# The mask's bias of layer 2's two attentions added on VectorE instead of GpSimd

## The edit

The add of the bias leaves GpSimd's `attention` and stands in VectorE's, between the multiplication by the mask and the maxima, with the same operands and semaphores; VectorE waits for its own add through `mbias`. The four order strings of the engines are rewritten for it: the letters of the 16 pieces drop out of GpSimd's, and VectorE's, ScalarE's and TensorE's are rearranged with as many letters of each stream as before. One of the four is shown, with the whole of the rest.

```diff
@@ TURNS, gpsimd (scalar, vector and tensor rearranged likewise)
-        "npppppppppppppppppnpppppppppppppppppMpMpppppppppppppMMpMppMpppMpppMpMppMppMMppMNMMNNNNNNMMNNNNNNNNMMMMNMNMMMMNNNNNMNNNNN"
+        "npppppppppppppppppppppppppppnpppppppMpMpppppppppppppMpMMppMppMpppppMpMMppMMpppNMMMNNNNNNMMNNNNNNNNNMNNMN"
...
@@ gpsimd
             def attention(g, a):
 
                 yield from norm(g, 3 + a)
-                for r4 in range(4):
-                    yield
-                    pool.wait_ge(*at(g, "mskd", 4 * a + r4 + 1))
-                    if a == 0:
-                        GT(pb[g][:, r4], pb[g][:, r4], selfb[:].unsqueeze(1).to_broadcast([P, 8, L]), ALU.add).then_inc(on(g, "mbias"), 1)
-                    else:
-                        s = pb[g][:, r4].rearrange("p (r h) k -> p r h k", r=PAIRS)
-                        GT(s, s, crossb[g][:].unsqueeze(2).to_broadcast([P, PAIRS, 4, L]), ALU.add).then_inc(on(g, "mbias"), 1)
...
@@ vector, attention(g, a)
                 for r4 in range(4):
                     yield
+                    dve.wait_ge(*at(g, "mskd", 4 * a + r4 + 1))
+                    if a == 0:
+                        V.tensor_tensor(pb[g][:, r4], pb[g][:, r4], selfb[:].unsqueeze(1).to_broadcast([P, 8, L]), ALU.add).then_inc(on(g, "mbias"), 1)
+                    else:
+                        s = pb[g][:, r4].rearrange("p (r h) k -> p r h k", r=PAIRS)
+                        V.tensor_tensor(s, s, crossb[g][:].unsqueeze(2).to_broadcast([P, PAIRS, 4, L]), ALU.add).then_inc(on(g, "mbias"), 1)
                     dve.wait_ge(*at(g, "mbias", 4 * a + r4 + 1))
                     V.tensor_reduce(mx[g][:, r4, :], pb[g][:, r4], AX, ALU.max).then_inc(vec_step, 1)
```

More of the change, by code:

```diff
@@ L166 @@
     scalar=(
-        "fqfeeeweeeqteeeeeetweeqtyeeeeetewyeeqeeteeeewteyeteqeeeteetyweetqteeteeteetwtyeetMMqMtteeMeettMeeytweeMMtqMMeeMtetetteetwyeetteett"
-        "tyNNNMMNMNNNMNNMMNMMMMMNNMNMMMMMMNMNNMMNNNMMMMNNMMNNNNNNMNNMMNNMMNMMMMMNNNNNNMMNMNNNMNMNNMNNNNNNNMNMNMNN"
+        "fqfeeeeweeqteeeeeewteeqtyeeeteeewyeeqeeteeeetweyetqeeeeteetyweetqteeteeteetwtyeetMMqMtteeMeettMteeyweeMMMqtMeetteeMtteteyweeetettt"
+        "tyNNNMMNMNNNMNNMMNMMMMNMNMNMMMMMMMNNNMMNNNMMMNNNMMMNNNNMNNNMMNNMMMMMNNNNNNNMMMMMNMNNNNMMNNNNNNNNNNMMNMNN"
     ),
     vector=(
-        "nnnnfqmmfmrfmwrmmttfqmrtmtmmrmttrmwtrmmtqrtmmtrnmmtmrntmnwtrmmtrtqmmxmrtmtrmmtrwmtnmtmrtmqttrmmtmrmtrwxMMMmmtMrqmmmrmmmrwrtmmtrqMM"
-        "mmrmmMMmrMMmrMxwmtmtrqmmMmrMmMMrMMMmMmMrMwtMMmmtMrMmmMrMMMMMMMxNNNMNNMNMNMNMNNMMMMNNNNMMNNMNNNNNNNNNMNNNNNNNMMMMNMNMMNNMMNNMMNNNMM"
-        "MNMNNMMMMMMMMMNNNNNNNMNNNMNNMMNNMNNMNMNNNNNMNNNNNMMNNMNMNMNMNMNMMNNMNNNNMNNMNNMNMNMNN"
+        "nnnnfqmmfmrmfrwmtmtrtqmmfrmmtmtmrrtwmtmtrqtmmtrnmmttmmnrwtmrmtrqtmxmmmrtmttrmwntrtmmmtnrmqtrmmttrmmtrxwMMMmmtMrqmmrmmrmmrwtmmtrMqM"
+        "mmrmmMMrMmMmrwxMtmtmrqmMmmMmrMMrMMmMmMMrMwtMMmtmMrMmmMrMMMMMMMxNNNMMNNNMNMNMNNMMMMNNNNMMNNMNNNNNNNNMNMNNNMNNNNMMNMNMMNNMMNNMMNNNMM"
+        "MNNNMMMMMMMMMMNNNNNNNMNNNMNNMMNNMNMMNNNNNNNNNNMNMNNNMMMNNMNMMMNMNNNNMMNNNNMNNNMNMNMNN"
     ),
     gpsimd=(
-        "npppppppppppppppppnpppppppppppppppppMpMpppppppppppppMMpMppMpppMpppMpMppMppMMppMNMMNNNNNNMMNNNNNNNNMMMMNMNMMMMNNNNNMNNNNN"
+        "npppppppppppppppppppppppppppnpppppppMpMpppppppppppppMpMMppMppMpppppMpMMppMMpppNMMMNNNNNNMMNNNNNNNNNMNNMN"
     ),
     tensor=(
-        "nfnfsfssfsftststtsvstvtstvtststvsttsvtvtssvttnvsvntssvtttstsvsttvtsvsttstvtvstvtsvvttsvtstvMMstMtMsvtstvststvstvtstvvtsvtstMvsMtMs"
-        "tMvtMvstMsMvtstMtsMvsMtMMtsMMttvvtsMtvsvMtstMMtMvvttvMvNNMNMNMNNMNMNNNMNNMMNMNNNMNMNNMNNNNMNNNMMMNMMNMMMMMNMNNNMMNMNMNMMNNNMMMMNNN"
-        "NNNNMMNNMMNNMNMNMNNNNNNNNMNNMMNMNMNNMNNMNNMNNNMMNN"
+        "nfnffsssfstsstttfstvstvstvtsststtvtsvtvtsvtstvnvsntssvtttstsvstvtvtstststvvtsvtstvttsvtvstvMMsMttMsvtsvtststvstvtsvtvtsvtstMvsMtMs"
+        "tMtMvsvMtstvMsMtsvtMstMMMttstMvvtMsMtvsMstvMMtMvtttvvMvNNMNMNMNNMNMNNNMNNMMNMNNNMNMNNMNNNNMNNNMMMNMMNMMMMMNMNNNMMNMNMNMNMNMMNNMMNN"
+        "NNNNMMNNMMNNMNMNMNNNNNNNNMNNMMNMNMMNMNNNNMNNNNMMNN"
     ),
```

## The program it belongs to

```python
def attention(q, k, v, mask):
    scores = jnp.einsum('bhqd,bhkd->bhqk', q, k) / jnp.sqrt(jnp.float32(HD))
    scores = scores * mask - 10000.0 * (1.0 - mask)
    probs = jax.nn.softmax(scores, axis=-1)
    return jnp.einsum('bhqk,bhkd->bhqd', probs, v)
...
ctx = merge_heads(attention(split_heads(q), split_heads(k), split_heads(v), ltor_mask))
...
ctx = merge_heads(attention(split_heads(q), split_heads(k), split_heads(v), cross_mask))
```

## The kernel as it stood

| | |
|---|---|
| time, median of 3 runs (range) | 385.55 us (385.05 to 402.33) |
| the profiled execution: its time, the span of its slowest core | 384.82 us, 383.0 us |
| granted TensorE clock of that core, mean | 0.956 |
| busy over the span: PE, DVE, ACT, POOL | 87%, 64%, 47%, 35% |
| busy from 195 to 383 us (188 us): PE, DVE, ACT, POOL | 159.8, 126.3, 76.5, 46.4 us |
| chain that ended last, share by engine: PE, DVE, ACT, POOL | 64%, 21%, 5%, 3% |

### One profiled run, no edit

How to read it: one execution, slowest core, us unless ns; L and a number is a source line. 1 busy time by engine, 2 the same in 40 slices (tenths; PEclk the granted TensorE clock), 3 DMA queues, 4 the chain that set the end, 5 groups by cost and what they waited for, 6 DMA issues and landing times.

```text
span 383.0 us, 6658 instructions; the slowest of 8 cores (379.8 to 383.0 us)
## 1 busy us (share of the span) xinstructions
PE 331.4 (87%) x2472; PEld 230.0 (60%) x2472; DVE 244.8 (64%) x552; ACT 178.4 (47%) x504; POOL 134.3 (35%) x136
## 2 busy tenths in 40 slices
PE   0999999998869999999768998468988798999993
PEld 0865565554435556775534787246666676778872
DVE  2347687784632654497975569986759956762544
ACT  1155665756255755763424323027145622733623
POOL 3123646534414264364932304470016602300000
PEclk9999999999986999999997899966999999999998
DMA  7999640000000000000000000000000000000001
GB/s 153 314 323 327 129 92 2 1 3 3 27 0 2 1 2 0 2 1 1 2 0 2 0 2 1 2 0 0 2 0 3 1 4 0 2 2 0 0 2 55
DMA packets 8145, 13.96 MB, mean 36 GB/s; under 512 B 3505, under 2 KB 7217, under 8 KB 7474
## 3 DMA queue, kind: packets, MB, share of 16 engines
q1 hardware_dynamic: 8114, 13.55, 12.4%
HBM read 13.02 MB, written 0.52 MB: 35 GB/s over the span
## 4 chain that ended last, share of the span: by engine, by line
PE 64%; DVE 21%; ACT 5%; issue 4%; POOL 3%; DMA 2%; SPq 0%; DVEq 0%; ACTq 0%; POOLq 0%
PE bank L583 8%; PE bank L602 7%; PE bank L691 7%; PE bank L618 7%; PE bank L707 6%; DVE av L1681 4%; PE bank L984 4%; PE bank L1009 4%; PE bank L555 2%; DVE nm L1514 2%; PE bank L567 2%; PE bank L673 2%; DMA fold_w<-in_wts_dram 2%; PE bank L957 2%; PE bank L719 2%
## 5 line engine op out<-in xcount | busy, mean ns | idle before, releaser
L1354 POOL TENSOR_TENSOR p<-p,rs 128x512 f32<-128x512 f32 x64 | 66.2, 1054 | 83.3 <-DVE rs L1521 83.3
L1114 ACT ACTIVATE p<-bank,nm 128x256 f32<-128x256 f32 x128 | 59.2, 474 | 48.4 <-DVE nm L1514 45.8
L1514 DVE TENSOR_REDUCE nm<-bank 128x2 f32<-128x512 f32 x64 | 42.1, 683 | 29.2 <-PE bank L583 29.1
L602 PE MATMUL bank<-wts,p 128*128 128x128 f32 x256 | 41.1, 287 | 9.6 <-POOL p L1354 4.8
L602 PEld LDWEIGHTS bank<-wts,p 128*128 128x128 f32 x256 | 28.1, 143 | 30.8 <-issue 15.6
L583 PE MATMUL bank<-c_d,q 64*128 64x256 f32 x256 | 38.1, 419 | 1.4 <-ACT p L1114 1.2
L618 PE MATMUL bank<-pt,v 128*64 128x256 f32 x256 | 36.2, 406 | 1.4 <-ACT pt L1128 0.8
L1371 POOL TENSOR_TENSOR rstd<-ve,nhalf 128x2 f32<-128x2 f32 x10 | 7.0, 703 | 75.2 <-DVE ve L1598 75.1
L583 PEld LDWEIGHTS bank<-c_d,q 64*128 64x128 f32 x256 | 24.1, 197 | 10.2 <-issue 7.8
L1528 DVE COPY pt<-bank 128x512 f32<-128x512 f32 x32 | 21.6, 684 | 11.1 <-PE bank L602 9.1
L1681 DVE TENSOR_TENSOR_SCAN av<-wsh,av 128x256 f32<-128x256 f32 x32 | 28.0, 915 | 0.0
(11 more groups left out here) (205 smaller groups left out, 616.4 us busy)
## 6 DMA issues: line engine op xcount, KB each, us to landing
wts<-in_wts_dram SPq DMA_DIRECT2D x4, 1856.0 KB, 20.7
x_d<-in_x_dram SPq DMA_DIRECT2D x4, 256.0 KB, 4.7
c_d<-in_ctx_dram SPq DMA_DIRECT2D x4, 256.0 KB, 6.8
wts<-in_wts_dram SPq DMA_DIRECT2D x1, 1024.0 KB, 12.1
fold_w<-in_wts_dram SPq DMA_DIRECT2D x2, 384.0 KB, 8.5
x_t<-in_x_dram SPq DMA_DIRECT2D x4, 128.0 KB, 6.0
sx<-in_ctx_dram SPq DMA_DIRECT2D x4, 128.0 KB, 13.3
out_dram<-xh SPq DMA_DIRECT2D x4, 128.0 KB, 1.8
```

Of the source, the lines that this page charges most:

```text
L602: last = tr(turn_bank(g, h)[:, kt * C + qt * P:kt * C + (qt + 1) * P], p0[:, h % 4, qt, kt * P:(kt + 1) * P], ident)
L1114: last = A(p0[:, h % 4, qt, :], ring(g, bank)[:, qt * C:(qt + 1) * C], ACT.Exp, bias=nm0[:, h % 4, qt:qt + 1], accum_out=rs0[:, h, qt:qt + 1])
L1354: GT(p0[:, h % 4], p0[:, h % 4], rs0[:, h].unsqueeze(2).to_broadcast([P, 2, C]), ALU.mult).then_inc(on(g, "l0_P"), 1)
L1514: V.tensor_reduce(nm0[:, h % 4, :], two(ring(g, RING_USE[g]["scores", n, h // 2] + h % 2)[:]), AX, ALU.max, negate=True).then_inc(on(g, "l ...
```

## Timing with the edit

New time over old: 1.0234, so slower.

The change made the kernel slower: the ratio of its time to the kernel before is 1.0234, 95% interval 1.0211 to 1.0257, about 9 us on 385.5 us. Of the change's six runs two count, 393.65 and 394.69 us; the other four (406.79 to 409.71 us), the profiled one among them, had some cores slowed to a granted clock of about 0.9, so the ratio leaves them out, and what follows of the change is read from cores 2, 3, 6 and 7 of the profiled execution (clock 0.957, spans 388.5 to 391.5 us; before 379.8 to 383.0 us over all cores).

The account below looks back on a forecast made before the run. The end was taken to hang mostly on TensorE, and in turns on VectorE in layer 2's attentions. Terms of +2.3, +1.2, 0 and +0.5 us, about +4, less 0.5 for orders, gave +3.5: 389.0 us, range 384.5 to 394.0.

Parts of the forecast that it names:

- the rewritten orders give back 0.5 us: All four order strings: their rewriting takes 0.5 us off the sum of about +4 us, leaving +3.5 us.
- an add on VectorE takes 0.69 us, 16 take 11.0 us, and the subtractions give back 1.9 us: Layer 2's attentions on VectorE: adds cost like undisturbed subtractions, 11.0 us; subtractions without GpSimd beside them return 16 x 0.12 us.
- group 0's cross-attention +2.3 us, group 1's self-attention behind it +1.2 us: Layer 2 on VectorE: the first lies whole on the chain, +2.3 us; the second follows and passes on about half, +1.2 us.
- group 0's self-attention 0, group 1's cross-attention +0.5 us: Layer 2: the first loses its wait and gains what it pays; the second runs beside 7.10 us of TensorE's MLP, perhaps +0.5 us.
- the 8.3 us forecast: VectorE's net load: 11.0 us of adds, less 1.9 us from subtractions and one 0.83 us wait; about 2.1 us an attention.
- The way to end not slower: Orders lay adds where VectorE waits for TensorE; uncontended subtractions and earlier GpSimd products shorten the chain: 384.5 us.

## Afterwards

### Why the prediction missed

The forecast was 389.0 us with a range up to 394.0 us; the change is at about 394.5 us (1.0234 x 385.5), slower as forecast and by two and a half times as much. The main cause of the outcome is two costs that stand in different places. The rewritten order of layer 0, which holds none of the moved adds, costs 4.0 us by itself (ratio 1.0105 for the kernel before with that order alone), and taking it out of the change gives back 6.2 us (1.0234 to 1.0074), of which some 4.6 us stand in layer 0. The adds on VectorE cost 3.7 us, in the one place where two attentions follow each other on VectorE: group 0's cross-attention and group 1's self-attention. With layer 0's old order the change still is 2.9 us slower than the kernel before.

- **Step: the rewritten orders give back 0.5 us.** This step failed. The forecast read only the stretch of the attentions and took the new strings as a small gain, without a row for it. But a string is one sequence for the whole program, and the diff rewrote TensorE's from its fifth letter on. Two effects of opposite sign were inside. Layer 0 lost 4.4 us (medians over the cores): 2.1 us up to VectorE's first maximum of the scores and 2.3 us behind it. The first came from one swapped pair in TensorE's string: a fold of weights whose load was still on its way was put ahead of a projection that was ready, and TensorE waited 0.9 to 3.0 us there; with the pair alone put back, the first maximum came at 22.20 us again (24.38 in the change, 22.26 before) and the ratio was 1.0158. From group 1's cross-attention on the new strings did help: with the adds on VectorE under the old strings (ratio 1.0150) group 1's cross-attention lost 1.3 us and the end, at a lower clock, 0.9 us; with the new ones both lost nothing.
- **Step: an add on VectorE takes 0.69 us, 16 take 11.0 us, and the subtractions give back 1.9 us.** Right: 0.68 us where nothing ran beside it, 11.7 us in all, and subtractions of 11.1 instead of 13.0 us. What was not priced is that the first add of group 0's self-attention ran beside GpSimd's product of the other group and took 1.39 us. VectorE's net load grew by 6.0 us (244.8 to 250.8 us) and not by the 8.3 us forecast, as layer 1's scans on VectorE fell from 28.0 to 25.2 us; with the adds moved under the old strings it grew by 7.9 us, to 252.7 us, and the kernel was yet faster than the change. So the load alone did not set the time.
- **Step: group 0's cross-attention +2.3 us, group 1's self-attention behind it +1.2 us.** Right in place and nearly in size: +3.7 us for both on each of the four cores read. The stretch from group 0's first cross mask to group 1's first self mask took 10.67 instead of 8.52 us, which is +2.2 us for the first; +1.5 us are left for the second, where the forecast took about half of an attention's load without a row for the half. VectorE did one thing after another for some 22 us, and nothing in the chain could hide an add.
- **Step: group 0's self-attention 0, group 1's cross-attention +0.5 us.** About right: +0.4 us in the stretch that holds the first, 0.0 in the second, which ended under 7.10 us of TensorE's MLP.
- **The way to end not slower**, that the new orders lay the adds where VectorE waits anyway, happened for one attention of four, group 1's cross-attention. It did not happen where two attentions run on VectorE without a gap.

What stays open: the two costs were measured at 4.0 us (layer 0's order alone) and 2.9 us (everything else of the change), 6.9 us, and together they make 9.0. On the median core they nearly add up: its span was 381.6 us before, 385.7 us with layer 0's order alone, 385.1 us with everything else and 389.6 us with both, so +4.1 and +3.5 for +8.0 us. Most of the gap is thus in the slowest core, which sets the time and which for the change is known from two runs only. TensorE's wait for the load differed from core to core (0.9 to 3.0 us); that this makes the gap was not shown, nor which letters make the 2.3 us in the middle of layer 0, where TensorE was idle for 0.8 us more and busy for 1.4 us more with the same matmuls.

### What to carry to other kernels

When a change comes with a rewritten order, price the order first and everywhere: compare each engine's sequence from its first instruction, and ask at every swap what the instruction that was put ahead waits for. Each engine here runs its sequence in order, so one instruction that waits for a load holds up a ready one behind it: one swapped pair cost 2.2 us on the median core, all 16 moved adds 3.7 us. Cutting both traces at a few common instructions shows which stretch lost the time. An elementwise operation that moves from an idle engine onto a busy one is paid where two chains of that engine run back to back (3.7 us for eight adds here), even if it takes half as long there (0.68 us against 1.26 to 1.74 us), because on the slower engine it ran beside the other work.

### What the runs showed of the hardware

VectorE and GpSimd slow each other only in some instructions. Beside GpSimd's adds a subtraction of two SBUF operands took 1.05 to 1.06 us instead of 0.69 us, and GpSimd's adds up to 1.74 us instead of 1.26 us; beside GpSimd's product of the other group, VectorE's add took 1.39 instead of 0.68 us. The last of these, in the timelines of core 3 of the change, GpSimd's and then VectorE's, where the second add has nothing of GpSimd's beside it:

```profile
253.67 1.27 POOL L1387 TENSOR_TENSOR av<-av,kvrg 128x512 f32<-128x512 f32 x1 [2.03 <-DVE av L1673]
```

```profile
254.10 1.39 DVE L1753 TENSOR_TENSOR av<-av,selfb 128x512 f32<-128x512 f32 x1
...
257.43 0.68 DVE L1753 TENSOR_TENSOR av<-av,selfb 128x512 f32<-128x512 f32 x1
```

Under the old order strings no add on VectorE took more than 0.69 us, so that 1.39 us came from where the new strings laid it. The maxima, with one SBUF operand, took 0.67 to 0.69 us in all kernels, beside GpSimd or not. The Trainium skill says in "SBUF — State Buffer", section "Who interferes with whom", that a VectorE instruction with two SBUF inputs contends with a GpSimd instruction that reads SBUF, and one with at most one SBUF input outside the two-port modes does not. This case's traces agree: 1.06 against 0.69 us for the subtraction, 0.67 to 0.69 us throughout for the maxima.
